# Routing in another order, and expert layers with copied stationary weights

**Profile.** How to read it: one execution, slowest core, us unless ns; L and a number is a source line. 1 busy time by engine, 2 the same in 40 slices (tenths; PEclk the granted TensorE clock), 3 DMA queues, 4 the chain that set the end, 5 groups by cost and what they waited for, 6 DMA issues and landing times.

```text
span 716.5 us, 12740 instructions
## 1 busy us (share of the span) xinstructions
PE 658.1 (92%) x4387; PEld 579.1 (81%) x4387; DVE 482.8 (67%) x1243; ACT 253.1 (35%) x727; POOL 217.1 (30%) x272
## 2 busy tenths in 40 slices
PE   7599999879978999999987899999999996999997
PEld 6388988737766777777767899999999995888885
DVE  4867777544521666555558788787877875788885
ACT  1165655437233333333351233323333222233222
POOL 0522121130221312322105444544445445122121
PEclk9589999968589999999996999999999998999999
DMA  8970000021202111111130000000000000000000
GB/s 243 330 196 1 2 2 2 1 80 53 113 27 81 38 30 46 38 30 45 23 118 1 1 2 2 1 1 1 1 2 1 1 1 1 10 21 24 23 22 24
DMA packets 24468, 29.37 MB, mean 41 GB/s; under 512 B 4851, under 2 KB 22293, under 8 KB 23893
## 3 DMA queue, kind: packets, MB, share of 16 engines
q1 hardware_dynamic: 20421, 21.34, 9.7%
q0 software_dynamic: 1872, 5.11, 2.7%
q10 hardware_dynamic: 2112, 2.10, 0.9%
HBM read 24.35 MB, written 4.19 MB: 40 GB/s over the span
## 4 chain that ended last, share of the span: by engine, by line
PE 68%; DVE 5%; issue 4%; ACT 1%; POOL 1%; POOLq 0%; DVEq 0%; ACTq 0%
PE ps L1566 13%; PE ps L1738 11%; PE ps L1664 9%; PE ps L1642 8%; PE ps L1651 4%; PE ps L1559 4%; PE ps L1657 4%; PE ps L1520 3%; PE ps L1632 1%; PE ps L1528 1%; PE ps L1506 1%; PE ps L1449 1%; PE ps L1615 1%; PE ps L1746 1%; PE ps L1458 1%
## 5 line engine op out<-in xcount | busy, mean ns | idle before, releaser
L1566 PE MATMUL ps<-w,work 128*128 x468 | 120.4, 380 | 0.3 <-ACT work L694 0.3
L1033 DVE TENSOR_TENSOR work<-ps,b 128x256 f32<-128x256 f32 x117 | 49.6, 424 | 75.7 <-PE ps L1566 74.6
L1566 PEld LDWEIGHTS ps<-w,work 128*128 128x128 f32 x468 | 79.8, 190 | 6.7 <-issue 0.6
L1664 PE MATMUL ps<-krbd,rot 128*128 128x154 f32 x512 | 79.7, 300 | 0.0
L694 ACT ACTIVATE work<-ps 128x256 f32<-128x256 f32 x117 | 44.9, 384 | 94.2 <-PE ps L1559 94.2
L497 POOL DMA_INDIRECT lg_all<-xn_dram,tok_i x39 | 38.3, 983 | 122.2 <-PE ps L1559 89.9
L1664 PEld LDWEIGHTS ps<-krbd,rot 128*128 128x128 f32 x512 | 72.8, 195 | 0.1
L525 POOL TENSOR_TENSOR pc<-pc,pmax 128x616 f32<-128x616 f32 x32 | 38.9, 1217 | 56.7 <-DVE pmax L1157 56.7
L521 POOL TENSOR_TENSOR pc<-pc,psm 128x616 f32<-128x616 f32 x32 | 39.7, 1241 | 43.4 <-DVE psm L1165 43.4
L1642 PE MATMUL ps<-vw_hi,pcT_hi 128*128 128x256 f32 (+1 forms) x160 | 48.6, 304 | 0.0
L1642 PE MATMUL ps<-vw_lo,pcT_hi 128*128 128x256 f32 (+1 forms) x160 | 45.6, 285 | 0.0
(11 more groups left out here) (255 smaller groups left out, 1541.7 us busy)
## 6 DMA issues: line engine op xcount, KB each, us to landing
w<-in_L_ffn_w SPq DMA_DIRECT2D x6, 1024.0 KB
b<-in_L_ffn_b SPq DMA_DIRECT2D x3, 1024.0 KB, 4.8
x<-in_x ACTq DMA_DIRECT2D x4, 512.0 KB, 10.0
xn_dram<-payload SPq DMA_DIRECT2D x16, 128.0 KB, 1.7
we<-in_L_ffn_We SPq DMA_DIRECT2D x2, 1024.0 KB, 7.4
out<-y SPq DMA_DIRECT2D x16, 128.0 KB, 1.7
trig<-in_c_trig SPq DMA_DIRECT2D x1, 1024.0 KB, 11.3
b<-in_L_xattn_w_out SPq DMA_DIRECT2D x1, 1024.0 KB, 12.1
```

The costliest lines, as they stand in the source:

```text
L1033: nc.vector.tensor_tensor(h0[:, s], ps[:, s, D:2 * D], b0[:, l, bass.ds(e, 1), :].squeeze(1), ALU.add).then_inc(sB["l_sb"], 1)
L1566: last = nc.tensor.matmul(ps[:, s, D:2 * D], hT[:, s, m, :], w0[:, bass.ds(e, 1), l, m, :].squeeze(1), start=m == 0, stop=m == DK - 1)
L1664: last = nc.tensor.matmul(ps[:, g, 2 * LK * q:2 * LK * (q + 1)], rot[:, g, w, q, :], krbd[:, w, v].rearrange("p a k -> p (a k)"), start=Fa ...
```

**Starting point.**

| What | us |
|---|---|
| median of 3 runs | 716.9 |
| the profiled execution's own time | 718.28 |
| its span in the trace | 716.5 |
| TensorE busy (PE) | 658.1 (92%) |
| TensorE weight loads busy (PEld) | 579.1 (81%) |
| VectorE busy (DVE) | 482.8 (67%) |
| ScalarE busy (ACT) | 253.1 (35%) |
| GpSimd busy (POOL) | 217.1 (30%) |
| first and last start of the expert matmuls, L1566 | 226.4 and 363.4 |
| one VectorE one-hot comparison of 128x1024, L1015 | 1.22 |
| one VectorE bias addition of 128x256, L1033 | 0.42 |
| one ScalarE eviction of 128x256, L694 | 0.38 |
| granted clock, 176 to 196 us | 0.50 |
| granted clock, 220 to 340 us | 1.00 |

**Task.**

```python
x = x + cross_attention_0(layernorm(x), ctx)          # 16 heads of 16
x = x + ffn_0(layernorm(x))                           # the part that the change acts on
x = x + cross_attention_1(layernorm(x), ctx, seg_id)  # latent attention with rope, masked by segment
x = x + ffn_1(layernorm(x))                           # top-2 of 8 experts, one layer each

def ffn_0(x):                                          # x (2, 1024, 256), E = 8 experts, K = 2
    logits = einsum('bsd,de->bse', x, gate_w) + gate_b
    probs = softmax(logits, axis=1)                    # over the 1024 tokens
    vals, idx = top_k(probs, 2)
    h = relu(einsum('bsd,edo->ebso', x, w1) + b1)
    h = relu(einsum('ebso,eop->ebsp', h, w2) + b2)
    y = relu(einsum('ebso,eop->ebsp', h, w3) + b3)
    w_tok, ind = weights and 0/1 indicators of the chosen experts, by token
    v = einsum('ebso,bse->eo', y, w_tok)               # one vector for each expert
    return einsum('bse,eo->bso', ind, v)
```

**Change tried.** Normalised tiles of ffn_0 get a buffer for all 16 and are made by VectorE in the last steps of attention 0; they are transposed and multiplied with the gate weights two tiles at a time, the first three pairs within that loop's last steps or right behind it. The gate bias goes into the maximum ahead of the exponential. Token numbers and weights are multiplied with the one-hot rows in one pass type (fp32r), the weight as a high and a low part, whose products are made on GpSimd; the copies of the value blocks are merged from 16 to 6 instructions for each batch, and both batches have a buffer. In the expert loop VectorE copies the first two layers' weights of a chunk's expert to a fixed place; they are the stationary operand and the tokens move, so the outputs are already transposed, and ScalarE evicts them with bias and ReLU. The last layer has the old form.

```diff
+        stage = room[:, 0:NSTR * HIDDEN * DK * D].rearrange("p (s l k d) -> p s l k d", s=NSTR, l=HIDDEN, k=DK)
...
+            # VectorE
+            def normalise2(n):
+                b, j = tile_at(0, n)
+                dve.wait_ge(sB["rstd"], 2 * n + 2)
+                dve.wait_ge(sA["x1_kept"], n + 1)
+                nc.vector.tensor_scalar(xng[:, n], x[:, b, j, :], mv[:, b, j, 0:1], rstd[:, b, j:j + 1],
+                                        ALU.subtract, ALU.mult).then_inc(sB["xn_ready"], 1)
+            BEFORE = {NT - 1: (2, 6), NT: (10, 14)}
+            BEHIND = {NT - 2: (0, 2), NT - 1: (6, 10)}
...
-                    nc.vector.tensor_tensor(pay[:, k, :, 0, :], hot[:, k], bcast(tokid[:], 2, NCH), ALU.mult)
-                    nc.vector.tensor_tensor(pay[:, k, :, 1, :], hot[:, k], bcast(top[:, k], 2, NCH), ALU.mult).then_inc(sB["payload"], 1)
+                    nc.vector.tensor_tensor(pay[:, k, :, 0, :], hot[:, k], bcast(tokid[:], 2, NCW), ALU.mult).then_inc(sB["payload"], 1)
...
-            def add_bias(it, k, e):
-                l, s = k // NSTR, k % NSTR
-                dve.wait_ge(sB["l_ps"], STEPS * it + k + 1)
-                nc.vector.tensor_tensor(h0[:, s], ps[:, s, D:2 * D], b0[:, l, bass.ds(e, 1), :].squeeze(1), ALU.add).then_inc(sB["l_sb"], 1)
+            def stage_weights(it, s, e):
+                wait(dve, sB["h_sb"], HIDDEN * NSTR * (it - 1) + NSTR + s + 1)
+                nc.vector.tensor_copy(bst[:, s], bT[:, :, bass.ds(e, 1), :].squeeze(2))
+                nc.vector.tensor_copy(stage[:, s], w0[:, bass.ds(e, 1), 0:HIDDEN].squeeze(1)).then_inc(sB["staged"], 1)
+            def add_bias(it, s, e):
+                dve.wait_ge(sB["l_ps"], STEPS * it + HIDDEN * NSTR + s + 1)
+                wait(dve, sB["v_done"], NSTR * (it - 1) + s + 1)
+                nc.vector.tensor_tensor(y0[:, s], ps[:, s, D:2 * D], b0[:, HIDDEN, bass.ds(e, 1), :].squeeze(1), ALU.add).then_inc(sB["l_sb"], 1)
...
+            # GpSimd
+            for k in range(TOP):
+                for v in range(2):
+                    last = nc.gpsimd.tensor_tensor(payload[:, NT * k:NT * k + NT, 1 + v, :], chhot[:, NT * k:NT * k + NT],
+                                                   bcast(thl[:, v, k].bitcast(F32), 2, NCW), ALU.mult)
+                last.then_inc(sB["weights_in"], 1)
...
             # ScalarE
             def value_blocks(b):
-                for q in range(NP2):
+                for g, (q0, nq) in enumerate(QGROUPS):
                     for a in range(2):
...
-            def evac(it, k):
-                l, s = k // NSTR, k % NSTR
-                act.wait_ge(sB["tp_ps"], STEPS * it + k + 1)
-                nc.scalar.activation(hT[:, s], ps[:, s, 0:D].rearrange("p (k q) -> p k q", k=DK),
-                                     ACT.Relu if l else ACT.Copy).then_inc(sB["tp_sb"], 1)
+            def gathered_inputs(it, s):
+                act.wait_ge(sB["tp_ps"], NSTR * it + s + 1)
+                nc.scalar.activation(hx[:, s], ps[:, 3 + s, 0:D].rearrange("p (k q) -> p k q", k=DK), ACT.Copy).then_inc(sB["tp_sb"], 1)
+            def hidden(it, l, s):
+                act.wait_ge(sB["l_ps"], STEPS * it + NSTR * l + s + 1)
+                for m in range(DK):
+                    last = nc.scalar.activation((h1, h2)[l][:, s, m], ps[:, 3 * l + s, P * m:P * m + P], ACT.Relu, bias=bst[:, s, l, m:m + 1])
+                last.then_inc(sB["h_sb"], 1)
...
+            # TensorE
+            def transpose_pair(p):
+                pe.wait_ge(sB["xn_ready"], PAIR * p + PAIR)
+                wait(pe, sB["xT_sb"], p - 1)
+                for k in range(DK):
+                    for a in range(PAIR):
+                        last = nc.tensor.transpose(ps[:, p % 2, PAIR * P * k + P * a:PAIR * P * k + P * a + P], xng[:, PAIR * p + a, P * k:P * k + P], ident[:])
+                last.then_inc(sB["xT_ps"], 1)
+            def gate(p):
+                pe.wait_ge(sB["xT_sb"], p + 1)
+                wait(pe, sB["lg_sb"], p - 1)
+                for k in range(DK):
+                    last = nc.tensor.matmul(ps[0:E, 2 + p % 2, 0:PAIR * P], gw[:, k, :], xnT2[:, p % 2, k, :], start=k == 0, stop=k == DK - 1)
+                last.then_inc(sB["lg_ps"], 1)
...
+            def transpose_inputs(it, s):
+                pe.wait_ge(gathered[s], 16 * (it + 1))
+                wait(pe, sB["h_sb"], HIDDEN * NSTR * (it - 1) + NSTR + s + 1)
+                for m in range(DK):
+                    last = nc.tensor.transpose(ps[:, 3 + s, P * m:P * m + P], g0[:, s, P * m:P * m + P], ident[:])
+                last.then_inc(sB["tp_ps"], 1)
+            def hidden_layer(it, l, s):
+                if l == 0:
+                    pe.wait_ge(sB["tp_sb"], NSTR * it + s + 1)
+                    pe.wait_ge(sB["staged"], NSTR * it + s + 1)
+                    wait(pe, sB["l_sb"], NSTR * (it - 1) + s + 1)
+                else:
+                    pe.wait_ge(sB["h_sb"], HIDDEN * NSTR * it + NSTR * (l - 1) + s + 1)
+                for m in range(DK):
+                    for k in range(DK):
+                        last = nc.tensor.matmul(ps[:, 3 * l + s, P * m:P * m + P], stage[:, s, l, k, P * m:P * m + P], (hx, h1)[l][:, s, k, :],
+                                                start=k == 0, stop=k == DK - 1)
+                last.then_inc(sB["l_ps"], 1)
+            def last_layer(it, s, e):
+                pe.wait_ge(sB["h_sb"], HIDDEN * NSTR * it + NSTR * (HIDDEN - 1) + s + 1)
+                for m in range(DK):
+                    last = nc.tensor.matmul(ps[:, s, D:2 * D], h2[:, s, m, :], w0[:, bass.ds(e, 1), HIDDEN, m, :].squeeze(1),
+                                            start=m == 0, stop=m == DK - 1)
+                last.then_inc(sB["l_ps"], 1)
             def chunks(it, e):
...
+                for l in range(HIDDEN):
+                    for s in range(NSTR):
+                        hidden_layer(it, l, s)
...
+                for s in range(NSTR):
+                    last_layer(it, s, e[s])
+                    if it < NIT - 1:
+                        transpose_inputs(it + 1, s)
```

More of the change, by code:

```diff
@@ L31 @@
 STEPS = NL * NSTR
+HIDDEN = NL - 1
 RING = 4
@@ L36 @@
 NP2 = H // 2
-CW = 17
+CW = 19
 SCALE = float(np.float32(1.0) / np.float32(np.sqrt(np.float32(2 * RD))))
 FMIN = float(np.finfo(np.float32).min)
-PAD = P + 2 * LK + P
+STRIDE = 2 * LK + P
+PADDED = P + NP2 * STRIDE + LK + 3
+PAIR = 2
+NPR = NT // PAIR
 VW1 = HD + 1
@@ L294, in build @@
         w0_in = sem("w0_in")
-        b0_in = [sem(f"b0_in{l}") for l in range(NL)]
+        b0_in = sem("b0_in")
         const_set = sem("const_set")
@@ L388, in _, with store @@
                 sp.dma_start(wkr[:, 1, RD * a + half:RD * a + RD], io["L1_xattn_w_k_rope"][:, 0:half]).then_inc(c_w, 16)
+            def store(n):
+                b, j = tile_at(0, n)
+                sp.wait_ge(sB["xn_ready"], n + 1)
+                sp.dma_start(io["xn_dram"][P * (TPB * b + j):P * (TPB * b + j + 1), :], xng[:, n, :]).then_inc(stored[n % RING], 16)
+            for n in range(NT - 2):
+                store(n)
             sp.wait_ge(sA["x1_ready"], NT)
@@ L392, in _ @@
                 sp.dma_start(dst[:], io[n]).then_inc(sB["const"], 16)
[L394 to L409, removed]
+            for n in range(NT - 2, NT):
+                store(n)
+            sp.wait_ge(sC["vw_ps"], 2 * NJ)
+            sp.dma_start(b0[:, HIDDEN], io["L0_ffn_b3"].partition_broadcast(P)).then_inc(b0_in, 16)
+            sp.wait_ge(sB["l_ps"], NL * NCH)
             for k in range(DK):
@@ L468, in body @@
                     deviation_of(2 * i + u - 2)
+                if 2 * i + u == NT - 1:
+                    pool.wait_ge(sA["s_ps"], NT)
+                    nc.gpsimd.memset(lg, 0.0).then_inc(sC["zero"], 1)
             pipeline(body)
             deviation_of(NT - 1)
-            nc.gpsimd.memset(lg, 0.0).then_inc(sC["zero"], 1)
-            nc.gpsimd.memset(work0[:], 0.0).then_inc(sC["zero"], 1)
+            pool.wait_ge(sB["xn_ready"], NT)
+            for b in range(B):
+                nc.gpsimd.memset(VBD[b], 0.0).then_inc(sC["zero"], 1)
             nc.gpsimd.memset(krbd[:], 0.0).then_inc(sC["kr_mul"], 1)
@@ L593, in _, with evac_xT2, evac_logits @@
             evac_q(0, 0)
+            def evac_xT2(p):
+                act.wait_ge(sB["xT_ps"], p + 1)
+                wait(act, sB["lg_ps"], p - 1)
+                nc.scalar.activation(xnT2[:, p % 2], ps[:, p % 2, :].rearrange("p (k q) -> p k q", k=DK), ACT.Copy).then_inc(sB["xT_sb"], 1)
+            def evac_logits(p):
+                act.wait_ge(sB["lg_ps"], p + 1)
+                if p == 0:
+                    act.wait_ge(sC["zero"], 1)
+                for b in range(B):
+                    last = nc.scalar.activation(lg[GROW * b:GROW * b + E, P * p:P * p + P], ps[0:E, 2 + p % 2, P * b:P * b + P], ACT.Copy)
+                last.then_inc(sB["lg_sb"], 1)
             def body(i, u):
@@ L634, in copies @@
```

(187 more changed lines are left out.)

191 lines of the change are left out of this document (107 added, 84 removed).

**Forecast.** The prediction took TensorE to bound both changed stages: 717 us less 18 us in the expert loop and 14 us in the routing stage gives 685 us, range 671 to 700.

**After the run.** Run time went down by 6.9%.

The changed kernel takes 668.3 us (median of 4 runs, 666.7 to 669.0) against 717.2 us (716.2 to 718.3): a ratio of 0.9315, 95% interval 0.9291 to 0.9339, so 48.9 us less. The forecast was 685 us.

The account below looks back on a forecast made before the run.

Parts of the forecast that it names:

- The expert loop, 18 us forecast: Expert loop: twelve transposes go per iteration, matmul time stays; 13 iterations save about 1.4 us each, about 18 us.
- the 1.22 us that served as a bound: Expert loop: each of VectorE's three 128x1024 weight copies takes at most 1.22 us, fitting under TensorE's 8.7 us.
- the waiting left over: Expert loop after the change: 0.4 us of waiting remains in each iteration beside 8.7 us of TensorE work.
- The waiting before: Expert loop before the change: some 0.7 us of a 10.5 us iteration is waiting, mostly for VectorE.
- The fear that the copies fall in series with TensorE: Expert loop: one staging buffer per chunk serialises three copies, 12.4 us an iteration, 737 us in all; chance of slower 0.04.
- The routing stage, 14 us forecast: Routing stage: about 17 us saved, less 3 us that the normalisations cost the attention tail, giving 14 us.
- The first term: Routing start: first normalisation (2.46 us) and its wait leave the chain; three gate pairs hide in attention's tail (some 5 us).
- the 3 us for the tail: End of attention 0: normalisations moved there were to lengthen it by 3 us, taken off the routing saving.
- The second term: Routing stage: the 16 value-block copies of 0.23 us leave the chain, saving 4 us.
- One-pass products: Routing products: one-pass routing halves 7 us of passes.
- The statement that the output-value products stay: Routing stage: the output-value products (9.71 us) remain, with no saving counted.

**Why the prediction had the direction and missed the size.**

**Main cause.** 48.9 us went, in two independent halves: about 24 us in the expert loop, where TensorE lost twelve transposes per iteration and its gaps, and about 27 us in the routing stage, where two stops of TensorE went, with passes at half clock beside them, one pass in two of the routing products, and 4.2 us of the keys and ranks. With the old expert loop in the new routing the kernel took 694.9 us instead of 668.3; with three parts of the routing undone one at a time it took 13.2 us (normalisation, gates and GpSimd's clearing), 7.9 us (the second batch's value-block copies) and 5.2 us (two passes) more, 26.3 us together, beside the 26.7 us that the stage lost in the trace. That the two figures are so close is partly luck, as none of the three undid the 4.2 us of the keys and ranks. The forecast was 685 us with a range of 671 to 700; the time fell 2.7 us under the range.

**The expert loop, 18 us forecast, 24 measured.** The forecast said that a hidden layer with the weights stationary costs as much as one with the tokens stationary (0.9 us) and that only the transposes go. That held: eight 128-column passes take 0.89 us against 0.87 for four of 256 columns, and with the twelve transposes put back as dead work the kernel took 686.7 us, 18.3 more. That VectorE's copies fit under TensorE held too: a copy takes 0.69 us, not the 1.22 us that served as a bound, and VectorE is busy 72.7 of 112.6 us. Mis-sized was the waiting left over: 0.4 us per iteration was allowed, and it is none, 112.6 us of TensorE work in 112.6 us. That is 13 x 0.4 = 5.2 us of the 6 us missed. (The waiting before was put at 0.7 us per iteration; TensorE's idle time was 6.1 us in 13, 0.47 each.)

**The fear that the copies fall in series with TensorE** (737 us) did not come true: an iteration is 112.6 / 13 = 8.66 us, against the 8.7 us summed up from the pass lengths.

**The routing stage, 14 us forecast, 26.7 measured.** This is the step that failed. Compared piece by piece from the end of attention 0's last product on, the two traces put 5.8 us of what was missed at the start of the stage, 4.2 us in the keys and ranks, and 2.2 us from the first batch of output values on.

The first term was the start of the stage: the first normalisation (2.46 us) and the wait before it (2.25 us), three gate pairs (5 us), less 3 us for a slower attention tail, together 6.7 us. Between the two traces it is 12.5 us. The stop was 6.0 us, not 4.7. The gates went from 16.8 to 9.5 us, as three pairs moved and the others are each made as one (1.55 us against 1.83 for two single tiles), and the exponential's piece grew by 0.8. And the 3 us for the tail were not lost: attention 0 ends at 146.3 us before and 146.4 after. Before, with TensorE waiting in the thin tail, the clock fell to 0.50 at 143 us; with the tail filled it stays at 1.00.

What the wait was for had not been asked, and the 2.46 us were taken for a normalisation's own length, which is 0.40 us. VectorE waited for GpSimd's clearing of the logits (a MEMSET of 0.94 us, ending at 149.29 us), and its first normalisation was then held up by the next clearing, of 2.82 us. With normalisation and gates alone put back the kernel took 676.1 us, and the stage was 6.1 us longer; with GpSimd's clearing ahead of them again it took 681.6, and the stage was 15.4 us longer. So the place of the clearing weighs more than that of the normalisation and gates, and the two together are worth 13.2 us and not 6 or 7, with the 2.2 us of a longer attention tail already taken off.

The Trainium skill ("SBUF — State Buffer", section "Who interferes with whom") says that VectorE in a two-port mode and GpSimd lock each other out of a shared pair of ports for a whole instruction, whichever comes first. The traces here agree that the hold lasts for the whole instruction: in the changed kernel one staging copy took 2.54 us beside a clearing of 1.82 us, and 0.69 + 1.82 is 2.51. Which of the two came first they do not tell, as that copy's record begins 0.16 us ahead of the clearing's.

The second term was the value-block copies, put at 4 us, the time for which TensorE stood still. That stop cost more than its length: in the kernel before the clock fell to 0.50 at 211 us, within the stop from 208.6 to 213.0, and stayed there to 217 us, and 32 passes of 256 columns took 9.71 us, where 0.217 us each would be 6.9. With the copies put late again TensorE stood for 2.8 us and the kernel took 7.9 us more. Not every stop has this price: one of 2.6 us in the kernel before (222.7 to 225.4 us) is followed by 1.00.

On the clock the Trainium skill ("TensorE: Matmul & The Clock Gate", section "What's actually happening") says that half rate is the default and activity releases it. The trace with the copies put late agrees: from 187 to 196 us, behind the stop, the clock is 0.50 and eight passes take 1.93 us in place of 0.84, and with TensorE at work all that time it is at 1.00 again from 197 us on.

**What held in routing.** One-pass products were put at half of 7 us and take 3.4 us; with two passes the kernel took 673.5 us, 3.7 us of it in the chain. The statement that the output-value products stay held for TensorE's work, but 18 of their passes (4.1 us from 190.4 us on) now run behind the last routing product, while the rows are fetched, so they are off the chain. That is more than given back: from the last product on the chain to the first expert matmul it takes 9.4 us now against 3.6 before, as the fetch is waited for until 199.4 us, and behind this wait the first 48 passes of the expert loop take 6.87 us, partly at half clock, where later ones take 5.39.

**What the forecast had no term for.** The keys and ranks got 4.2 us shorter (19.44 to 15.25). By the two traces some 2.3 us of it are six of the sixteen key products, which now run while the exponential is taken (4.25 us for sixteen before, 1.93 for ten after); 1.1 us are idle time of TensorE (1.25 to 0.11); the rest goes with the clock (0.54 to 0.59 on average). No run undid this alone. The other parts were undone one at a time, and how much they overlap wasn't tried.

**What to carry to other kernels.**

Where a loop is transposes, matmul and eviction, see whether the other operand can be the stationary one: with 128-row tiles the pass time stays and the transposes go, at the price of a copy by an engine that has time. A stop of TensorE is to be priced with the passes that run at half clock behind it, where there are any, not by its length alone; the passes behind a stop, compared with the same shape elsewhere, give that price before anything is built. Work that only moves to another place needs a term of its own: here it was products that came to run in what had been a wait. And before a wait is priced, look at what the other engines do in it: here it was GpSimd clearing buffers that nobody needed yet.

**What the runs showed of the hardware.**

One VectorE instruction at a time was held up beside GpSimd's clearing. A normalisation of 128x256 took 4.29 us beside two clearings of 2.14 us, and 2.45 us beside one of 2.82 us in the kernel before; the median is 0.40, and with no clearing beside them all sixteen took 0.41. In the changed kernel one of 39 staging copies fell beside such a clearing (timeline, columns as above; overlapping lengths of VectorE's pipeline included):

```profile
194.29 0.68 DVE L1102 COPY b<-w 128x1024 f32 x1
...
194.96 2.54 DVE L1102 COPY b<-w 128x1024 f32 x1
195.12 1.82 POOL L530 MEMSET vsum<- 128x2048 f32 x1
```

It costs nothing there, as TensorE waits longer for the rows: the third chunk's fetch took 5.5 us to land against a median of 2.8 us, in the time in which the bias of the last layer (1 MB) was loaded, from 194.5 us on. That this load is what slowed the fetch wasn't tried.

Short fp32 matmuls with a new stationary operand each time cost hardly more per column than long ones: 48 passes of 128 columns in 5.39 us, 0.112 us each, beside 0.87 us for four of 256 columns, 0.217 each, so 3% more. The weight loads are busy for 106.7 of the loop's 112.6 us, and still hidden: TensorE shows no idle time in it.
